# Chunk-end matmuls of a fused graph convolution and Mamba-2 block: zero-padded 128-column weights replaced by pairs of 64-column weights

**Profile.** How to read it: one execution, slowest core, us unless ns; L and a number is a source line. 1 busy time by engine, 2 the same in 40 slices (tenths; PEclk the granted TensorE clock), 3 DMA queues, 4 the chain that set the end, 5 groups by cost and what they waited for, 6 DMA issues and landing times.

```text
span 235.4 us, 3246 instructions; the slowest of 8 cores (221.8 to 235.4 us)
## 1 busy us (share of the span) xinstructions
PE 185.3 (79%) x920; PEld 121.6 (52%) x920; DVE 149.9 (64%) x447; ACT 127.9 (54%) x326; POOL 91.8 (39%) x128
## 2 busy tenths in 40 slices
PE   0000754798959989999999798959999977999974
PEld 0000321345543555444545566758689657678974
DVE  0111361557655768407946999995829998776983
ACT  2121232366764496144897599763469772497321
POOL 8200310111112337020064145481348794469762
PEclk9999999799995999999999999975559997799999
DMA  4988999999999800000020002000002100020103
GB/s 52 178 175 235 207 249 206 286 246 373 284 261 329 237 12 1 3 0 0 0 45 3 1 0 46 3 0 0 0 3 46 45 1 3 1 45 0 49 0 91
DMA packets 14770, 21.85 MB, mean 93 GB/s; under 512 B 2848, under 2 KB 8224, under 8 KB 14752
## 3 DMA queue, kind: packets, MB, share of 16 engines
q1 hardware_dynamic: 14752, 21.65, 36.0%
HBM read 19.55 MB, written 1.05 MB: 87 GB/s over the span
## 4 chain that ended last, share of the span: by engine, by line
PE 37%; DVE 22%; DMA 22%; issue 7%; SPq 6%; ACT 3%; POOL 1%; POOLq 0%; DVEq 0%; ACTq 0%
DMA work<-in_adj_t 22%; PE bank L1199 7%; PE bank L1233 6%; PE bank L1293 3%; DVE graph L923 3%; SPq L287 3%; PE bank L1349 2%; DVE graph L973 2%; DVE Mx L953 2%; PE bank L1246 2%; PE bank L1355 2%; PE bank L1350 2%; PE bank L1352 2%; DVE state L964 2%; DVE xdtb L937 2%
## 5 line engine op out<-in xcount | busy, mean ns | idle before, releaser
L1199 PE MATMUL bank<-graph,xd 128*128 128x512 f32 x80 | 43.6, 691 | 7.0 <-DVE xd L785 7.0
L759 DVE TENSOR_TENSOR graph<-graph,work 128x512 f32<-128x512 f32 (+7 forms) x26 | 22.0, 849 | 36.0 <-DMA work<-in_adj_t 36.0
L513 ACT ACTIVATE graph<-graph 128x512 f32<-128x512 f32 (+7 forms) x26 | 19.9, 766 | 41.1 <-DVE graph L759 41.1
L1213 PE MATMUL bank<-ident,graph 128*128 128x128 f32 x120 | 15.9, 277 | 30.5 <-ACT graph L513 30.5
L351 POOL TENSOR_TENSOR rsd<-deg,half 128x1 f32<-128x1 f32 x16 | 9.6, 597 | 67.5 <-DVE deg L772 67.5
L1213 PEld LDWEIGHTS bank<-ident,graph 128*128 128x128 f32 x120 | 13.4, 141 | 37.9 <-issue 26.1
L923 DVE SCALAR_TENSOR_TENSOR graph<-graph,cw 128x512 f32<-128x512 f32 x36 | 30.1, 840 | 0.5 <-ACT graph L574 0.3
L1199 PEld LDWEIGHTS bank<-graph,xd 128*128 128x128 f32 x80 | 16.9, 224 | 25.6 <-issue 21.1
L1293 PE MATMUL bank<-xnT,w_in 128*128 128x512 f32 x40 | 23.8, 685 | 0.0
L523 ACT ACTIVATE graph<-bank 128x512 f32<-128x512 f32 (+3 forms) x36 | 18.6, 527 | 8.1 <-PE bank L1213 8.0
L1233 PE MATMUL bank<-graph,xd 128*128 128x512 f32 x48 | 22.4, 598 | 0.0
(11 more groups left out here) (113 smaller groups left out, 391.5 us busy)
## 6 DMA issues: line engine op xcount, KB each, us to landing
graph<-in_adj SPq DMA_DIRECT2D x5, 448.0 KB, 10.2
work<-in_adj_t SPq DMA_DIRECT2D x5, 448.0 KB, 12.3
graph<-in_adj SPq DMA_DIRECT2D x5, 384.0 KB, 11.1
work<-in_adj_t SPq DMA_DIRECT2D x5, 384.0 KB, 12.4
graph<-in_adj SPq DMA_DIRECT2D x5, 320.0 KB, 8.0
work<-in_adj_t SPq DMA_DIRECT2D x5, 320.0 KB, 9.9
graph<-in_adj SPq DMA_DIRECT2D x6, 256.0 KB, 8.1
work<-in_adj_t SPq DMA_DIRECT2D x6, 256.0 KB, 8.9
```

Of the source, the lines that this page charges most:

```text
L513: a_.activation(cols, cols, ACT.Relu, accum_out=rsp[:, j, slot:slot + 1]).then_inc(relu_done, 1)
L759: v_.tensor_tensor(cols, cols, at[n % RING][:, 0:(b - a) * P], ALU.add).then_inc(added, 1)
L1199: ins = t_.matmul(p_lap[q][:, :], xd[:, k, :], S_[:, k, q * LT:(q + 1) * LT], start=(k == 0), stop=(k == KT - 1))
L1213: ins = t_.transpose(p_mir[m % 4][:, (i - i0) * P:(i - i0 + 1) * P], S_[:, i, k * P:(k + 1) * P], ident[:, :])
```

**Starting point.**

| what | before |
|---|---|
| device time, median of 3 runs | 235.51 us (234.69 to 238.46) |
| profiled execution, span of its slowest core | 235.4 us (its own device time is not listed apart from the three runs) |
| spans of the 8 cores in it | 221.8 to 235.4 us |
| TensorE matmuls busy, share of the span | 185.3 us, 79% (920 instructions) |
| TensorE weight loads busy | 121.6 us, 52% |
| VectorE busy | 149.9 us, 64% |
| ScalarE busy | 127.9 us, 54% |
| GpSimd busy | 91.8 us, 39% |
| chain of waits that ended last | TensorE 37%, VectorE 22%, DMA 22%, issue 7% |

**Computes.**

```
Y_diag = einsum('bcln,bcsn,bhcls,bcshp->bclhp', Cc, Bc, Lmat, xdt)     # inside a chunk, 4 heads of 64
states = einsum('bcln,bhcl,bclhp->bchpn', Bc, decay_states, xdt)       # what the chunk adds to the state
h      = h * chunk_decay + states                                      # from chunk to chunk
Y_off  = einsum('bcln,bchpn,bhcl->bclhp', Cc, prevs, exp(A_cum))       # what the state gives to the chunk
Y      = Y_diag + Y_off + xh * D
```

**Modification.** The zero columns go: `xdtb` holds 5 blocks of 64 columns, next to each other. Each of the six matmuls that read it has a weight of 64 columns and writes 64 partitions of the PSUM bank, the lower or the upper half by turns. The two matmuls with the state stay as they were but come last, and the wait for `ce_done` (their operand) goes there with them. The memset that made the zeros, and VectorE's wait for it, go too.

```diff
-        xdtb = sb("xdtb", [P, 2, 2 * H * HD + 2 * DS])
-        xdtp = xdtb[:, :, :].rearrange("p a (h d) -> p a h d", h=H + 1)
-        Bp = xdtb[:, :, (2 * H - 1) * HD:]
+        xdtb = sb("xdtb", [P, 2, H + 1, HD])
...
-                if j == 0:
-                    g_.memset(xdtb[:, :, :], 0.0).then_inc(consts_pool, 1)
...
-                                 xdtp[:, cb, 0:H, 0:HD].rearrange("p (j h) d -> p j h d", h=2),
+                                 xdtb[:, cb, 0:H, :].rearrange("p (j h) d -> p j h d", h=2),
...
-                if n == 0:
-                    dve.wait_ge(consts_pool, 2)
...
-                v_.tensor_tensor(xdtp[:, cb, :, 0:HD], tg[:, 0:DI + DS].rearrange("p (h d) -> p h d", h=H + 1),
+                v_.tensor_tensor(xdtb[:, cb, :, :], tg[:, 0:DI + DS].rearrange("p (h d) -> p h d", h=H + 1),
...
                 pe.wait_ge(m_done, n + 1)
-                pe.wait_ge(ce_done, n + 1)
                 wait(pe, yst_done, n)
                 wait(pe, state_done, n)
...
                 for j in range(2):
-                    y = p_y[:, j * P:(j + 1) * P]
-                    xp = xdtb[:, cb, :]
-                    t_.matmul(y, xp[:, 4 * j * HD:4 * j * HD + P], Mx[:, cb, 2 * j, :], start=True, stop=False)
-                    t_.matmul(y, xp[:, (4 * j + 1) * HD:(4 * j + 1) * HD + P], Mx[:, cb, 2 * j + 1, :],
-                              start=False, stop=False)
-                    t_.matmul(y, state[:, cb, j, :], CE[:, cb, j, :], start=False, stop=True)
+                    for hh in range(2):
+                        half_y = p_y[hh * HD:(hh + 1) * HD, j * P:(j + 1) * P]
+                        t_.matmul(half_y, xdtb[:, cb, 2 * j + hh, :], Mx[:, cb, 2 * j + hh, :], start=(j == 0), stop=False,
+                                  skip_group_check=True)
                 pe.wait_ge(xdd_done, n + 1)
                 for hh in range(2):
-                    ins = t_.matmul(p_y[:, 2 * P:3 * P], Bp[:, cb, (1 - hh) * DS:(1 - hh) * DS + P],
-                                    xdd[:, cb, hh, :, :].rearrange("p j d -> p (j d)"), start=(hh == 0), stop=(hh == 1))
+                    t_.matmul(p_y[hh * HD:(hh + 1) * HD, 2 * P:3 * P], xdtb[:, cb, H, :],
+                              xdd[:, cb, hh, :, :].rearrange("p j d -> p (j d)"), start=False, stop=True, skip_group_check=True)
+                pe.wait_ge(ce_done, n + 1)
+                for j in range(2):
+                    ins = t_.matmul(p_y[:, j * P:(j + 1) * P], state[:, cb, j, :], CE[:, cb, j, :], start=False, stop=True,
+                                    skip_group_check=True)
                 ins.then_inc(mid_mm, 1)
```

**Forecast.** It took TensorE and VectorE to set the pace in turns. Shorter chunk ends were to save 5.4 us, with about 1 us back where VectorE ends last and nothing for memset and wait: 231 us, range 226 to 237 us.

**After the run.** Change in run time: +1.0%.

The changed kernel took 237.81 us (median of 20 runs, 235.94 to 242.27) and the kernel before, beside it, 237.67 us (20 runs, 233.49 to 240.29). The ratio is 1.010, with a 95% interval of 1.0066 to 1.0134. Ratios here leave out runs in which one die was slowed or which took over 1.5% longer than the fastest of their kernel, so some rest on few runs; the medians are those of all runs. A second set of runs gave 1.004 (0.994 to 1.014). The two medians lie only 0.1% apart, so the change is between nothing and about one per cent slower; 231 us was forecast.

A forecast was written before the change was run, and what follows sets the result against it.

The forecast's parts named there:

- 5.4 us less at the chunk ends: Seven chunk ends on the chain after 120 us: three at half clock and four at full clock save 5.4 us.
- about 1 us of it taken back: Of the 5.4 us saved at chunk ends, about 1 us was expected back where VectorE then ends last.
- neighbours on different halves of the array run side by side: At each chunk end, records overlap: eleven slots instead of sixteen, saving 1.07 us at half and 0.56 us at full clock.
- the seven counted: At a chunk end, twelve narrow records in about seven slots, beside four whole ones with the state: eleven instead of sixteen.
- the path: On the chain after 120 us, seven of sixteen chunk ends count: 5.4 us saved, about 1 us of it back.
- the way to the other side: Halves do not overlap, thinner TensorE work lengthens half-clock stretches by one of 10 us: about 241 us; slower by over 2%: 0.14.
- The memset and the moved wait: Both were said to lie off the chain and were counted as nothing.

**Why the prediction was wrong.**

The forecast of 231 us counted 5.4 us less at the chunk ends (the eight matmuls that close each of the sixteen chunks), about 1 us of it taken back where VectorE ends last, and nothing for TensorE's clock. By the medians of the eight cores 1.9 us arrived between the first and the last chunk end where 4.4 us were forecast, and behind the last chunk end the kernel lost 2.1 us. The sum is 0.2 us, as the medians of 237.67 and 237.81 us have it.

The main cause of the measured outcome is that TensorE's clock took back what had arrived. With the change a core spends 48.4 us at half clock instead of 26.9, and the time behind the last chunk end grew from 6.9 to 9.0 us. 1.8 us of this is the last output product: its sixteen records took 3.94 us on all eight cores before and, at half clock, 5.76 us on six of the eight after the change. The rest is its wait for VectorE, 0.74 us after the chunk end instead of 0.43 (medians). First and last rows of that product, before:

```profile
227.10 1.13 PE L1385 MATMUL bank<-wc,graph 128*128 128x128 f32 x8 [0.43 <-DVE x L997]
...
230.35 0.68 PE L1385 MATMUL bank<-wc,graph 128*128 128x128 f32 x4 [0.26 <-DVE x L997]
```

and after:

```profile
225.26 2.05 PE L1380 MATMUL bank<-wc,graph 128*128 128x128 f32 x8 [0.93 <-DVE x L991]
...
229.84 1.19 PE L1380 MATMUL bank<-wc,graph 128*128 128x128 f32 x4
```

- That neighbours on different halves of the array run side by side was right, and the size came out. 0.56 us per chunk end at full clock and 1.07 at half clock were forecast. On the slowest core of each kernel a full-clock chunk end went from 2.05 us (222.91 to 224.96) to 1.52 us (218.79 to 220.30), which is 0.53 us, and a half-clock one from 3.60 us (157.34 to 160.94) to 2.64 us (156.91 to 159.55), 0.96 us. The size is partly luck: the twelve narrow records took six slots and not the seven counted, 0.11 us better at full clock, and the first whole record behind them started after 0.20 us instead of 0.11, 0.09 us worse. The reason given, that only neighbours in program order overlap, was not borne out: with both matmuls of one half issued ahead of both of the other, the sixteen chunk ends still took 28.7 us, against 28.5.
- The failed step is the path: three chunk ends at half clock and four at full clock were to give 5.4 us, with about 1 us of it back. This priced the old chain at the old clock and put too little on VectorE: 9.1 us of TensorE time went from the sixteen chunk ends and 1.9 us arrived, so that 3.5 of the 5.4 us did not come through instead of 1, and the stretch behind the last chunk end, which the sum has at nothing, took another 2.1 us, 1.8 of them by the clock. From 175 to 194 us VectorE is busy 18.80 of 19 us, as in the same stretch before, while TensorE's busy time there fell from 16.52 to 14.13 us. The clock is not all of what is missing: between the first and the eighth chunk end, cores that had the full clock all the way took 43.2 us with wide weights in the new order (three cores) and 42.4 us with narrow weights and added matmuls (two cores). That is 0.8 us for seven chunk ends that save about 3.7 us (an estimate, 7 x 0.53 us); the added matmuls may hide a part.
- The clock was named as the way to the other side, but tied to halves that do not overlap, and given little weight. The overlap is what emptied TensorE: on the slowest core it was busy 2.73 of the 5 us in which the clock fell, and, on a core before the change, 4.21 us at the same place, where the clock stayed full. The first eight records of the output product then took 2.05 us instead of 1.13.
- That it is the missing work is shown from both sides. Where the kernel before lost three of its eight matmuls per chunk end, with wide weights and the old order, the half-clock time rose to 46.6 us and the last stretch to 9.2 us. Where the changed kernel got matmuls that nobody reads in all chunks, the half-clock time was 25.6 us (three runs; 28.0 us over all ten). With such matmuls behind the last four chunk ends alone, the last stretch went from 9.0 to 7.5 us and the output product back to 3.94 us. What the lost clock costs the whole kernel is not settled: with the added work in all chunks the ratio to the kernel before was 0.990 (0.983 to 0.998), but from three of ten runs, and the median of the ten, 238.31 us, is not below the 237.55 us of the kernel before; with the late work alone the ratio was 1.004 (0.995 to 1.013).
- The memset and the moved wait were counted as nothing. With the order and the wait alone changed the last stretch took 7.0 us and the kernel 237.15 us (4 runs), 237.55 us before, so no cost of them shows. The memset was not tried by itself.

The Trainium skill, page "TensorE: Matmul & The Clock Gate", section "Why this matters for your kernels", says that idle gaps between bursts of matmuls drop the clock in the middle of a kernel. The traces agree in direction: 2.73 of 5 us busy, with one gap of 1.33 us, shorter than that section has it, then a granted clock of 0.50. In another place they differ, and the measurement decides: on the slowest core of the kernel before, the clock stood at half from 157 to 162 and from 171 to 176 us while TensorE was busy all the time.

What stays open: whether the change is 1% slower or nearly even (1.010 in one set, 1.004 with an interval that holds 1 in the other), why two of the eight cores kept most of the full clock in the last stretch, and why half-clock time between the eighth and the last chunk end stays near 7 us where the work was put back.

**What to carry to other kernels.**

Time taken from TensorE is worth something only where TensorE ends last, and the granted clock is not a constant of the sum: before counting a saving, look at what TensorE's share of busy time becomes in the stretches where another engine sets the pace, and price the stretch behind them at half clock as a rival. A test is cheap: add matmuls that nobody reads to an idle PSUM bank, off the chain, and see whether the half-clock time and the stretch behind them get shorter with more work. Whether the whole kernel gains by it needs many runs: here ten did not settle it.

**What the runs showed of the hardware.**

- Float32 matmuls with 64 weight columns on the two halves of the array ran in pairs: at full clock their twelve records started two by two, about 6 ns apart, one pair every 0.11 us, where whole matmuls started one record every 0.11 us. With the two halves issued one after the other the records still started two by two, 13 ns apart. The Trainium skill, page "TensorEngine Tiling (Array Packing)", section "Tiling Modes", says that different tiles work in parallel; the traces agree, with 6 slots for 12 records. The same section says that a change of the tiling mode drains the engine: from the last narrow record's start (219.390 us) to the first whole one's (219.593) it was 0.20 us instead of 0.11.
- Taking three of eight matmuls away at each chunk end brought a core from 26.9 to 46.6 us at half clock, and the kernel's median was 0.993 of the one before it (4 and 13 runs, no interval).
- From its first to its last record the output product behind the last chunk end took 3.94 us at a granted clock of 1.00 and 5.76 us at 0.50. That is 1.46 times as long and not twice: at full clock TensorE also waited for VectorE in between, 0.45 and 0.26 us on the core of the rows above, and at half clock no such wait is left.
